# Gated cross attention on one core: softmax stages and second-half evictions reordered, PSUM divided into one value bank and three job banks

**Profiler page.** How to read it: one execution, slowest core, us unless ns; L and a number is a source line. 1 busy time by engine, 2 the same in 40 slices (tenths; PEclk the granted TensorE clock), 3 DMA queues, 4 the chain that set the end, 5 groups by cost and what they waited for, 6 DMA issues and landing times. The chain is left out here.

```text
span 2741.4 us, 40006 instructions
## 1 busy us (share of the span) xinstructions
PE 2151.0 (78%) x14428; PEld 1320.9 (48%) x14428; DVE 1754.9 (64%) x2988; ACT 1520.6 (55%) x2618; POOL 921.5 (34%) x1928
## 2 busy tenths in 40 slices
PE   4778879697987969788787767677768686579999
PEld 2445555454554545455454444444445444344444
DVE  3767766666676766767767666666767676545332
ACT  2666566665656666566656566666666666522000
POOL 1132524335252433525344433424243424220000
PEclk8889999898998989899899888988979798789999
DMA  5354544544544354543754656564646554620001
GB/s 147 88 101 101 96 100 78 124 78 102 101 93 103 77 124 79 105 96 76 175 113 95 147 106 130 93 144 91 139 100 129 119 106 94 123 92 31 31 0 54
DMA packets 751489, 272.94 MB, mean 100 GB/s; under 512 B 713128, under 2 KB 719272, under 8 KB 749248
## 3 DMA queue, kind: packets, MB, share of 16 engines
q1 hardware_dynamic: 745680, 269.06, 46.0%
q10 hardware_dynamic: 5616, 1.38, 0.3%
HBM read 70.90 MB, written 23.30 MB: 34 GB/s over the span
## 5 line engine op out<-in xcount | busy, mean ns | idle before, releaser
L743 ACT ACTIVATE A_slots<-A_slots,A_mins 112x750 f32<-112x750 f32 x512 | 469.3, 917 | 426.0 <-DVE A_mins L867 424.4
L753 ACT ACTIVATE A_hl<-A_slots,A_rnorm 112x750 f16<-112x750 f32 x512 | 470.9, 920 | 310.0 <-POOL A_rnorm L988 289.0
L877 DVE SCALAR_TENSOR_TENSOR A_hl<-A_slots,A_rnorm,A_hl 112x750 f16<-112x750 f32 x512 | 518.0, 1012 | 154.0 <-ACT A_hl L753 152.8
L986 POOL TENSOR_SCALAR A_rnorm<-A_sums 112x1 f32<-112x1 f32 x512 | 115.5, 226 | 1158.2 <-ACT A_slots L743 1147.7
L867 DVE CUSTOM_DVE_ANT_0 A_slots<-ps_ring,A_neg 112x750 f32<-112x750 f32 x512 | 479.2, 936 | 18.5 <-PE ps_ring L575 1.2
L835 DVE SCALAR_TENSOR_TENSOR A_kk<-ps_tr,A_bk,A_kk 64x375 f16<-64x375 f32 x384 | 233.7, 609 | 232.9 <-ACT A_kk L734 230.0
L641 PE MATMUL ps_tr<-A_cT,arena 128*128 128x375 f16 x768 | 260.6, 339 | 75.4 <-DVE A_kk L835 53.0
L574 PE MATMUL ps_ring<-A_kk,arena 128*112 128x375 f16 x512 | 190.1, 372 | 164.5 <-DVE A_mins L867 164.1
L988 POOL TENSOR_TENSOR A_rnorm<-A_rnorm,A_minus_one 112x1 f32<-112x1 f32 x512 | 291.1, 569 | 42.6
L595 PE MATMUL ps_pv<-A_pt,A_v 128*64 128x224 f16 (+3 forms) x4608 | 291.7, 290 | 8.5 <-DMA A_pt<-A_hl 8.5
L595 PEld LDWEIGHTS ps_pv<-A_pt,A_v 128*64 128x64 f16 (+3 forms) x4608 | 242.4, 115 | 69.5 <-issue 52.1
(11 more groups left out here) (149 smaller groups left out, 3666.7 us busy)
## 6 DMA issues: line engine op xcount, KB each, us to landing
ctx_parts<-A_cT SPq DMA_DIRECT2D x8, 1500.0 KB, 6.0
A_cT<-ctx_parts SPq DMA_DIRECT2D x8, 1500.0 KB, 8.0
A_rows<-in_ctx_dram SPq DMA_DIRECT2D x48, 224.0 KB
A_pt<-A_hl SPq DMA_TRANSPOSE x512, 3.5
arena<-_ffn_expert_weights_dram SPq DMA_DIRECT2D x8, 1024.0 KB, 6.4
A_rows<-in_x_dram SPq DMA_DIRECT2D x16, 448.0 KB, 4.3
x_after<-A_rows SPq DMA_DIRECT2D x16, 448.0 KB, 3.4
A_rows<-x_after SPq DMA_DIRECT2D x16, 448.0 KB, 4.1
```

What stands on the lines that cost most here:

```text
L743: nc.scalar.activation(slots[:, n % 2, :], slots[:, n % 2, :], ACT.Exp, bias=mins[:, n % 4:n % 4 + 1], scale=-1.0, accum_out=sums[:, n % 4 ...
L753: nc.scalar.activation(hl[:, n % HL, 0, 0:M], slots[:, n % 2, :], ACT.Copy, scale=rnorm[:, n % 4:n % 4 + 1]).then_inc(s["p_hi"], 1)
L877: nc.vector.scalar_tensor_tensor(out=hl[:, n % HL, 1, 0:M], in0=slots[:, n % 2, :], scalar=rnorm[:, n % 4:n % 4 + 1], in1=hl[:, n % HL, 0, ...
```

**Starting point.**

- median of 3 runs: 2744.62 us (2743.66 to 2752.01)
- the profiled execution: 2743.19 us, span 2741.4 us
- TensorE matmuls busy: 2151.0 us (78%)
- VectorE busy: 1754.9 us (64%)
- ScalarE busy: 1520.6 us (55%)
- GpSimd busy: 921.5 us (34%)
- mean granted TensorE clock: 0.895

**Computes.**

```python
# B, S, D = 8, 224, 512; ctx is (8, 750, 512); 16 heads
x = x + tanh(g_xattn[0]) * L0_xattn(layernorm(x), ctx)     # head dim 64
x = x + tanh(g_ffn[0])   * L0_ffn(layernorm(x))
x = x + tanh(g_xattn[1]) * L1_xattn(layernorm(x), ctx)     # head dim 32
x = x + tanh(g_ffn[1])   * L1_ffn(layernorm(x))            # 8 experts, top 2
# xattn: q, k, v = x@Wq+bq, ctx@Wk+bk, ctx@Wv+bv
#        p = softmax(mask(q @ k.T / sqrt(head dim)), over the 750 keys)
#        out = (p @ v) @ Wo + bo
# L0_ffn: a softmax over a dimension of size 1 in its heads, then a residual and a layernorm
```

**Patch.** Within a step, ScalarE takes the exponential of unit n first, then the high parts of the jobs, then the high part of the probabilities of unit n-1 (before, that came first). VectorE takes the minimum of unit n, then the low parts of the jobs of step n-1 (before, of step n, and last), then the low part of the probabilities of unit n-2 (before, n-1, and directly behind the minimum). The transposing DMA and GpSimd's copies of Q follow one step later too. `slots` has three entries for two. The job banks become three: the two of `ps_tr` and bank 1 of `ps_pv`; the products with V keep one bank for two. The stage for ctx rows has six places for three, all loaded at step 0 of an odd item, and the weight stage six for four. Some jobs change their step by one or two.

```diff
-KRING, HL, KP = 5, 3, 768
+KRING, PS, HL, KP = 5, 3, 3, 768
...
-        return k3 + [(2, "ctxT", x, 0), (3, "ctxT", x, 1), (3, "ctxT", x, 2), (4, "ctxT", x, 3), (5, "ctxT", x, 4),
+        return k3 + [(3, "ctxT", x, 0), (3, "ctxT", x, 1), (4, "ctxT", x, 2), (4, "ctxT", x, 3), (5, "ctxT", x, 4),
...
-        slots = sb("slots", [ST, 2, M])
+        slots = sb("slots", [ST, PS, M])
...
-        shared_rows = sb("rows", [P, 5 * D])
+        shared_rows = sb("rows", [P, 8 * D])
...
+        def job_bank(r):
+            return ps_tr[:, r % 3, :] if r % 3 < 2 else ps_pv[:, 1, :]
...
                 def load_ctx(k, t):
-                    if t >= 3:
-                        sp.wait_ge(s["job_full"], plan.index["ctxT", k, t - 3] + 1)
...
-                            for t in range(3):
+                            for t in range(MT):
                                 load_ctx(k + 1, t)
-                        if 4 <= i < 7:
-                            load_ctx(k + 1, i - 1)
...
-                    if 1 <= n <= NU:
-                        move(n - 1)
+                    if 2 <= n < NU + 2:
+                        move(n - 2)
...
# TensorE
-                    if opens and tile >= 2:
-                        pe.wait_ge(s["ao_lo_done"], tile - 1)
+                    if opens and tile >= 1:
+                        pe.wait_ge(s["ao_lo_done"], tile)
...
-                    o = ps_tr[:, r % 2, :]
-                    if r >= 2:
-                        pe.wait_ge(s["job_free"], r - 1)
+                    o = job_bank(r)
+                    if r >= 3:
+                        pe.wait_ge(s["job_free"], r - 2)
...
# ScalarE, step n
-                    if 1 <= n <= NU:
-                        probability_high(n - 1)
                     if n < NU:
                         exponential(n)
...
                     for r in plan.at[n]:
                         high_part(r)
+                    if 1 <= n <= NU:
+                        probability_high(n - 1)
...
# VectorE
-                    if n >= 2:
-                        dve.wait_ge(s["p_lo"], n - 1)
+                    if n >= PS:
+                        dve.wait_ge(s["p_lo"], n - PS + 1)
...
# VectorE, step n
                     if n < NU:
                         masked_minimum(n)
-                    if 1 <= n <= NU:
-                        probability_low(n - 1)
-                    gg = (n - 3 - PV_LAG) // 4
-                    if n % 4 == (3 + PV_LAG) % 4 and 0 <= gg < NU // 4 and plan.group_tile(gg)[3]:
+                    gg = (n - 4 - PV_LAG) // 4
+                    if n % 4 == (4 + PV_LAG) % 4 and 0 <= gg < NU // 4 and plan.group_tile(gg)[3]:
                         tile_k, e, _, _ = plan.group_tile(gg)
                         output_low(4 * tile_k + e)
-                    for r in plan.at[n]:
+                    for r in plan.at[n - 1] if n else ():
                         low_part(r)
+                    if 2 <= n < NU + 2:
+                        probability_low(n - 2)
...
# GpSimd, step n
-                    for r in plan.at[n]:
+                    for r in plan.at[n - 1] if n else ():
                         if jobs[r][0] == "Q":
```

More of the change, by code:

```diff
@@ L159, in job_steps @@
                      (6, "wT", x, 5), (7, "wT", x, 6), (7, "wT", x, 7), (8, "K", x, (0, 0)), (8, "wT", x, 8),
[L160 to L163, removed]
+                     (9, "K", x, (0, 1)), (9, "wT", x, 9), (10, "wT", x, 10), (10, "wT", x, 11),
+                     (11, "wT", x, 12), (11, "wT", x, 13), (12, "wT", x, 14), (12, "wT", x, 15), (13, "xT", x, 0),
+                     (13, "xT", x, 1), (14, "Q", x, 0), (14, "K", x, (1, 0)), (15, "K", x, (1, 1)), (15, "V", x, 0)]
     late = [(26, "xT", x, 0), (27, "xT", x, 1), (28, "Q", x, 0), (29, "Q", x, 1), (30, "Q", x, 2)]
     if k == L0_ITEMS:
-        steps = [(s, "V", k, 2 + s) for s in range(4)] + [(4, "K", k, (2, 0)), (5, "K", k, (2, 1))] + outs
-        steps += [(8, "Q", k, 2), (9, "K", k, (3, 0)), (10, "K", k, (3, 1)), (11, "Q", k, 3)]
+        steps = [(s, "V", k, 1 + s) for s in range(5)] + [(5, "Q", k, 1)] + outs
+        steps += [(7, "K", k, (2, 0)), (8, "K", k, (2, 1)), (8, "Q", k, 2), (9, "K", k, (3, 0)), (10, "K", k, (3, 1)), (11, "Q", k, 3)]
         steps += [(14, "K", x, (0, 0)), (15, "K", x, (0, 1)), (16, "V", x, 0), (17, "V", x, 1), (18, "K", x, (1, 0)),
@@ L302, in ctx_stage @@
         def ctx_stage(t):
-            return shared_rows[0:MP, (2 + t % 3) * D:(3 + t % 3) * D]
+            return shared_rows[0:MP, (2 + t) * D:(3 + t) * D]
         def wt_stage(c):
-            return shared_rows[:, (2 + c % 4) * D:(3 + c % 4) * D] if c % 4 < 3 else arena[:, 11776:12288]
+            return shared_rows[:, (2 + c % MT) * D:(3 + c % MT) * D]
+        def job_bank(r):
+            return ps_tr[:, r % 3, :] if r % 3 < 2 else ps_pv[:, 1, :]
         def mask_of(k):
@@ L394, in attention_layers @@
                  "small", "late_loaded", "scaled", "norm_scaled", "q_zeroed", "hl_zeroed", "experts_loaded"]
-        names += [f"moved{i}" for i in range(HL)] + [f"ctx_loaded{i}" for i in range(3)]
-        names += [f"piece{i}" for i in range(9)] + [f"wt_loaded{i}" for i in range(4)]
+        names += [f"moved{i}" for i in range(HL)] + [f"ctx_loaded{i}" for i in range(MT)]
+        names += [f"piece{i}" for i in range(9)] + [f"wt_loaded{i}" for i in range(MT)]
         with Sems(nc, names) as s, nc.Block() as block:
@@ L416, in load_ctx @@
                 def load_ctx(k, t):
-                    if t >= 3:
-                        sp.wait_ge(s["job_full"], plan.index["ctxT", k, t - 3] + 1)
                     b = plan.items[k].b
                     rows = a["ctx_1024"][b, t * MP:(t + 1) * MP, :]
-                    sp.dma_start(ctx_stage(t)[0:112, :], rows[0:112, :]).then_inc(s[f"ctx_loaded{t % 3}"], 16)
-                    sp.dma_start(ctx_stage(t)[112:MP, :], rows[112:MP, :]).then_inc(s[f"ctx_loaded{t % 3}"], 16)
+                    sp.dma_start(ctx_stage(t)[0:112, :], rows[0:112, :]).then_inc(s[f"ctx_loaded{t}"], 16)
+                    sp.dma_start(ctx_stage(t)[112:MP, :], rows[112:MP, :]).then_inc(s[f"ctx_loaded{t}"], 16)
                 def load_x(k):
@@ L453, in load_wt @@
                     n, i = wt_pieces[c]
-                    if c >= 4:
-                        sp.wait_ge(s["job_full"], plan.index["wT", L0_ITEMS, c - 4] + 1)
-                    sp.dma_start(wt_stage(c), w[1][n][i * P:(i + 1) * P, :]).then_inc(s[f"wt_loaded{c % 4}"], 16)
+                    if c >= MT:
+                        sp.wait_ge(s["job_full"], plan.index["wT", L0_ITEMS, c - MT] + 1)
+                    sp.dma_start(wt_stage(c), w[1][n][i * P:(i + 1) * P, :]).then_inc(s[f"wt_loaded{c % MT}"], 16)
                 def load_residual(k):
@@ L503, in _ @@
                 load_piece(1)
-                for t in range(3, MT):
-                    load_ctx(0, t)
                 for c in range(2, len(pieces)):
@@ L523, in _ @@
                             load_x(k + 1)
-                            for c in range(3):
+                            for c in range(MT):
                                 load_wt(c)
                         if i == 3:
-                            sp.wait_ge(s["job_full"], plan.index["Q", k, 3] + 1)
-                            load_wt(3)
                             load_parts(k + 1)
@@ L531, in _ @@
                             load_mask(k + 1)
-                        if 4 <= i < 10:
+                        if 5 <= i < 10:
                             for c in (2 * i - 4, 2 * i - 3):
@@ L594, in values @@
                                 at = h % L.group * L.dh
-                                last = nc.tensor.matmul(ps_pv[at:at + L.dh, tile % 2, 0:S],
+                                last = nc.tensor.matmul(ps_pv[at:at + L.dh, 0, 0:S],
                                                         v[0:n, k % 2, v_part, m, h * L.dh:(h + 1) * L.dh],
@@ L609, in job @@
                     h16, l16 = wh[layer], wl[layer]
-                    o = ps_tr[:, r % 2, :]
-                    if r >= 2:
-                        pe.wait_ge(s["job_free"], r - 1)
+                    o = job_bank(r)
+                    if r >= 3:
+                        pe.wait_ge(s["job_free"], r - 2)
                     if kind == "ctxT":
-                        pe.wait_ge(s[f"ctx_loaded{j % 3}"], 32 * (2 * (k // 2) + j // 3 + 1))
+                        pe.wait_ge(s[f"ctx_loaded{j}"], 32 * (k // 2 + 1))
                         for t in range(KT):
@@ L624, in job @@
                     elif kind == "wT":
-                        pe.wait_ge(s[f"wt_loaded{j % 4}"], 16 * (j // 4 + 1))
+                        pe.wait_ge(s[f"wt_loaded{j % MT}"], 16 * (j // MT + 1))
                         for t in range(KT):
@@ L742, in exponential @@
                         act.wait_ge(s["p_lo"], n - 3)
-                    nc.scalar.activation(slots[:, n % 2, :], slots[:, n % 2, :], ACT.Exp, bias=mins[:, n % 4:n % 4 + 1],
```

(27 more changed lines are left out.)

**Predicted.** TensorE was taken to bound the attention stages, through waits as well as work. Gains of 80, 60 and 50 us less 40 us of new waits net 150 us: 2744.6 - 150 is about 2595 us, range 2500 to 2690 us.

**Outcome.** The changed kernel takes 2449.34 us (median of 4 runs, 2443.02 to 2452.19), the kernel before 2744.14 us (2743.59 to 2752.01).

The account below looks back on a forecast made before the run.

Parts of the forecast that it names:

- TensorE's waits bound the attention stages, not its work: Attention stages, 2450 us: TensorE bounds them, but not by its work alone; it stands still for roughly 580 us.
- Half of the 166.1 us ahead of scores would come back: TensorE ahead of scores, waiting for VectorE's earlier minimum: about half of 166.1 us comes back, 80 us.
- The ctx stages would bring 60 us: TensorE's waits for ctx rows: six stages let all loads start early, saving about 60 of 80.9 us.
- The third bank would take away some 50 us: TensorE ahead of Q and K jobs: third job bank removes perhaps 50 of 113 us, as low parts come later.
- New waits: TensorE ahead of K behind the last ctx transpose, and for the one value bank: about 40 us lost.
- The clock would give nothing in the end: TensorE's clock, 0.93 where busier and 0.88 where less busy, adds a little, left for VectorE to eat.
- The way to the other side: Steps with two jobs: later low parts use up the third bank, costing 224 us, about 2780 us; slower 0.09.

**Why the prediction was right in direction and too small.**

**The main cause.** The new order and the third job bank each take away one of two waits that stand in for each other, and only together do they let TensorE run. With six stages everywhere, so that only order and banks differ (the layers in us, from the first to the last score matmul of the profiled executions):

| | time | layer 0 | layer 1 |
|---|---|---|---|
| old order, two job banks | 2696.67 | 1236.9 | 1009.2 |
| old order, three job banks | 2631.13 | 1174.4 | 1004.7 |
| new order, two job banks | 2646.77 | 1320.8 | 866.1 |
| new order, three job banks (the change) | 2449.34 | 1130.7 | 865.9 |

The six buffers for ctx rows and weights alone are worth 47 us (2743.55 to 2696.67). From there the banks alone bring 66 us and the order alone 50, but both 247: 132 us belong to neither by itself. "New order" holds the third slot and a few moved job steps too; these weren't tried alone, nor were the banks without the stages.

- **In layer 1 the order does it all, 143 us.** The third bank brings 4.5 us there under the old order and none under the new one. Under the old order it only moves the wait: TensorE's waits for VectorE ahead of jobs fall from 103.3 to 27.8 us, those ahead of scores grow from 161.6 to 245.8 us. The new order alone leaves 48.6 and 41.1 us. Layer 1 has at most one job in most steps, and where TensorE waited for a bank there, VectorE was late with it; a chain through three engines set the pace. The timeline of the kernel before, in a step with a Q job, shows it:

```profile
1764.59 1.79 ACT L727 ACTIVATE arena<-ps_tr,A_bq 32x224 f16<-32x224 f32 x4
1766.42 1.83 DVE L826 SCALAR_TENSOR_TENSOR arena<-ps_tr,A_bq,arena 32x224 f16<-32x224 f32 x4 [1.99 <-ACT arena L727]
...
1768.28 0.94 DVE L867 CUSTOM_DVE_ANT_0 A_slots<-ps_ring,A_neg 112x750 f32<-112x750 f32 x1
...
1769.26 0.92 ACT L743 ACTIVATE A_slots<-A_slots,A_mins 112x750 f32<-112x750 f32 x1 [0.54 <-DVE A_mins L867]
1769.28 0.56 PE L574 MATMUL ps_ring<-A_kk,arena 128*112 128x375 f16 x1 [4.72 <-DVE A_mins L867]
```

  VectorE idles for 1.99 us while ScalarE writes the high part, then takes the low part, and only then the minimum, whose scores had been ready since about 1764.6; TensorE stands for 4.72 us. In the changed kernel the minimum comes first and the low part belongs to the step before, so its high part is nearly always there: VectorE's idle time ahead of K's low parts fell from 230.0 to 16.8 us, and in all of layer 1 VectorE is busy for 689.60 of 865.9 us (80%), where it had been for 692.58 of 1008.0 us (69%).

- **In layer 0 the order alone costs 84 us** (1236.9 to 1320.8), **and with the third bank it gains 44** (1174.4 to 1130.7). Layer 0 often has two jobs in a step. A low part one step later keeps its bank longer, and the next job but one needs it. TensorE's waits for VectorE ahead of layer 0's jobs show it: with two banks they are 194.1 us under the old order and 208.5 under the new one, which takes none of them away; with three banks they are 123.0 and 56.6 us. The 84 us that the order alone costs are for the most part not in these waits, which grow by 14 us: waits for ctx rows are 30 us where there were none, products with V wait 22 us, weight rows 6, and matmuls take 11 us more. No run shows what brings these. Under the new order that one bank is worth 199 us (2648.12 us with two job banks and one value bank, 2449.34 us with three).

Now the steps of the forecast, which was 2595 us.

- **TensorE's waits bound the attention stages, not its work: right.** Its idle time fell from 590.4 to 382.4 us of the span, by 208 of the 291 us that the span lost.
- **Half of the 166.1 us ahead of scores would come back, 80 us: the right mechanism, too small.** 48.7 us are left, so 117 us came back. The order alone brings that, from 163.6 to 41.8 us with six stages and two job banks.
- **The ctx stages would bring 60 us: somewhat too large.** The wait for ctx rows fell by 29 us in the changed kernel, to 51.8; with the six buffers as the only change it fell to 9.5 us, and the time by 47. That faster steps leave the loads less time isn't enough to explain it: with the new order and two job banks layer 0 was slower than in the kernel before, and TensorE still waited 39.4 us for ctx rows. The cause stays open.
- **The third bank would take away some 50 us, "not all, because the low parts now come a step later": this step failed.** All of TensorE's waits for VectorE ahead of its jobs, added over every row of that view, were 297 us before and 101 after, 196 us less. I had looked at two of the rows, 113 us, and held the later low part against the bank, when the bank is what the later low part needs. With six stages and nothing else changed the same sum is 327 us. From there the new order alone leaves 291 us; the third bank alone leaves 177 us, but the wait ahead of scores grows from 164 to 255 us; the bank added to the new order takes away 190 us. The rows of one kernel can't show this: whichever engine is late, TensorE waits at the next thing it needs, and to take away one wait is to meet the other.
- **New waits, ahead of K behind the last ctx transpose and for the one value bank, would cost 40 us: too small, and mostly the wrong ones.** K's jobs wait 17 us for the low part of a ctx transpose, 2 us before and 22 with six stages and nothing else changed; that is inside the 101 us above. The single value bank cost 1 us, less than the runs scatter, when it was tried with two job banks. What cost more was not named: the products with V wait 64 us more for the transposing DMA, 30 us more before them are idle time for which the profile shows no wait (issue), and scores wait 33 us for GpSimd's copies of Q, 127 us in all.
- **The clock would give nothing in the end, as VectorE would eat it: wrong.** For the same 14428 matmuls TensorE was busy 83 us less (2151.0 to 2068.0), and VectorE had 315 us of idle time in layer 1 (1008.0 less 692.6). By layer, the kernel before and then the changed one (PEclk is the granted clock):

```profile
core 0: us, PE busy (x) PEld busy (x) DVE busy (x) ACT busy (x) POOL busy (x), PEclk, DMA share, GB/s
93.20:1368.00 1274.80, 1037.33 (x7235) 670.97 (x7234) 873.10 (x1478) 793.59 (x1370) 499.93 (x998) 0.91 0.48 99
1372.10:2380.10 1008.00, 735.49 (x5232) 466.33 (x5230) 692.58 (x1160) 642.05 (x1098) 383.29 (x848) 0.86 0.57 116
...
83.60:1214.30 1130.70, 990.95 (x7211) 665.62 (x7210) 868.23 (x1471) 776.21 (x1366) 559.11 (x990) 0.93 0.55 112
1222.40:2088.30 865.90, 698.51 (x5254) 467.41 (x5255) 689.60 (x1163) 628.64 (x1098) 445.85 (x848) 0.90 0.68 135
```

  The granted clock rose from 0.91 to 0.93 of its faster level, 2.4 GHz, in layer 0 and from 0.86 to 0.90 in layer 1. Scaled by that, the busy time falls by 22 and 33 us, an estimate of 55 of the 83 us. The rest is not the clock by this working. TensorE's matmuls ran in 183 unbroken stretches instead of 326, and a score matmul lasts 0.32 us but starts 0.16 us behind the one before it, so each stretch fewer saves about 0.16 us: 23 us, an estimate too; no run parts the two. The Trainium skill, in Perfetto Trace Analysis, Matmul Optimizations, says that the matmul engine's power follows its utilization and that matmuls should run back to back; by that rule the trace agrees, in direction.
- **The sum.** With the measured sizes, 117 + 29 + 196 - 127 + 83 is 298 us, against the 291 us by which the span shrank. Job waits brought 146 us more than forecast, matmul time 83 and the wait ahead of scores 37; the ctx rows brought 31 us less and the new waits cost 87 more. So the forecast's miss would have been larger if two of its errors had not gone the other way.
- **The way to the other side, that later low parts use up the third bank: it does not happen with three banks, and it does with two.** There layer 0 loses 84 us against the old order, 14 of them in more waits for banks, though even then the kernel stays ahead of the one before, at 2646.77 us.

The Trainium skill, in Perfetto Trace Analysis, Optimization Strategy, says that the same gap repeating on the engine that should be saturated can mean too few buffers. Here that holds for layer 0, by 62 us of bank under the old order and 190 to 194 under the new one; in layer 1 TensorE stood ahead of scores some hundred times, 161.6 us in all with six stages, and a third job bank made that 245.8 us.

**What to carry to other kernels.**

Where two engines share the emptying of a PSUM bank, let the second one do its half a step later, behind its own part of the main chain, and give the ring one more bank in the same change: here the order alone lost 84 us in the layer with two jobs a step, the bank alone gained 62, and together they gained 106. Before adding up the waits of a table, ask for each whether the engine, once freed, would only stand at the next row; two waits that end in the same engine's program are one term. A buffer whose users come four steps apart, like the second bank for the products with V, is the place to take the bank from.

**What the runs showed of the hardware.**

GpSimd's one-column operations became longer though nothing in them changed: in a mean of all 512, L980 went from 226 to 364 ns, which is 71 us over the run. In the kernel with VectorE's old order it is 223 ns again, so it goes with the order. The timeline of the changed kernel shows one such case:

```profile
1510.23 1.00 DVE L871 SCALAR_TENSOR_TENSOR A_hl<-A_slots,A_rnorm,A_hl 112x750 f16<-112x750 f32 x1
...
1510.43 0.87 POOL L980 TENSOR_SCALAR A_rnorm<-A_sums 112x1 f32<-112x1 f32 x1 [3.60 <-ACT A_slots L737]
1511.37 0.94 DVE L861 CUSTOM_DVE_ANT_0 A_slots<-ps_ring,A_neg 112x750 f32<-112x750 f32 x1
1511.39 0.57 POOL L982 TENSOR_TENSOR A_rnorm<-A_rnorm,A_minus_one 112x1 f32<-112x1 f32 x1
```

L980, 0.22 us by itself, starts inside VectorE's low part, which reads both of its inputs from SBUF, and ends 0.07 us behind it. L982 runs beside the minimum, one of whose inputs lies in PSUM, and keeps its 0.57 us. The whole run bears it out: 218 of the 512 L980 start inside such a low part and take 557 ns in the mean; 70 start beside a minimum and take 221 ns, none more than 223. L982's mean rose too, from 569 to 676 ns; the 84 of them that start inside a low part take 1231 ns in the mean, the 180 beside a minimum 567. The Trainium skill, GPSIMD Engine Reference, Specifications, says that GpSimd shares its SBUF interfaces with VectorE and contends with instructions that have two SBUF inputs; the trace agrees. No run here prices it in the kernel's time.
